# Recommendation tower: ids of the hot tables broadcast by transfer as 16-bit integers, dense features delivered turned, low parts of table chunks made in two pieces

### What does this kernel compute?

```python
e = jnp.stack([tbl_0[ids[:, 0]], tbl_1[ids[:, 1]], ..., tbl_25[ids[:, 25]]], axis=1)   # 512 x 26 x 128
combined = jnp.concatenate([dense[:, None, :], e], axis=1)                            # 512 x 27 x 128
inter = jnp.einsum('bnd,bmd->bnm', combined, combined)[:, TRIU_I, TRIU_J]             # 351 pairs
h = jnp.concatenate([dense, inter, dense], axis=1)                                    # 512 x 607
h = jnp.maximum(h @ W_top1 + b_top1, 0.0)                                             # 512
h = jnp.maximum(h @ W_top2 + b_top2, 0.0)                                             # 256
y = h @ W_top3                                                                        # 512 x 1
```

### What does the change do?

The host passes the hot ids as 16-bit integers; five transfers, one for each pair of tables, write them to 125 partitions each. The selecting matrix, the spreading matmuls, and the copies out of PSUM are gone; 15 warm-up transposes replace 5 + 5. The comparison that makes a one-hot reads 16-bit integers and writes the same floats. The host passes the dense features transposed, and they are loaded straight into `denseT`. The low part of a chunk is made in two instructions, for the first two blocks and for the others, with a one-hot ahead of each. The first load in the queue is now the broadcast of the first pair's ids, before the ids that the gathers need.

```diff
-WARM_UP = [5, 5]
+WARM_UP = 15
+LOW_CUT = 2
+def low_pieces(q):
+    ends = sorted({0, min(LOW_CUT, blocks_of(q)), blocks_of(q)})
+    return list(zip(ends, ends[1:]))
+def low_to(q, n=0):
+    return sum(len(low_pieces(i)) for i in range(q)) + n
...
-        hot_ids_all = sb("hot_ids_all", [HOT_P, HOT, BATCH])
+        hot_ids_all = sb("hot_ids_all", [HOT_P, HOT, BATCH], INT16)
...
+            def load_hot_ids(p):
+                at, n = slot(HOT_PAIRS[p][0]), len(HOT_PAIRS[p])
+                sp.dma_start(hot_ids_all[:, at:at + n, :].rearrange("p h b -> p (h b)"),
+                             hot_ids[at:at + n, :].rearrange("(o h) b -> o (h b)", o=1).broadcast_to(
+                                 [HOT_P, n * BATCH])).then_inc(hot_ids_loaded[p], 16)
...
-            sp.dma_start(hot_ids_int, hot_ids[:, :]).then_inc(hot_ids_loaded, 16)
+            load_hot_ids(0)
             sp.dma_start(ids_all[:, :, :], ids.rearrange("(p t) f -> p t f", t=TILES)).then_inc(ids_loaded, 16)
             for q in range(len(CHUNKS)):
+                p, a, b = CHUNKS[q]
+                if a == 0 and p >= 1:
+                    load_hot_ids(p)
                 load_hot(q)
                 if q == DENSE_AFTER:
-                    sp.dma_start(dense_rows[:, :, :], dense.rearrange("(p t) d -> p t d", t=TILES)).then_inc(
-                        dense_loaded, 16)
+                    sp.dma_start(denseT[:, :, :], dense_cols.rearrange("d (t b) -> d t b", b=P)).then_inc(dense_loaded, 16)
...
-            def spread_ids(p):
-                for h, f in enumerate(HOT_PAIRS[p]):
-                    last = nc.tensor.matmul(ids_spread[int(p == 1)][:, h, :], pick[:, slot(f), :], hot_ids_row[:, :],
-                                            start=True, stop=True)
...
-                    if c == 0:
-                        pe.wait_ge(lo_ready, q + 1)
+                    for n, (first, end) in enumerate(low_pieces(q)):
+                        if c == first:
+                            pe.wait_ge(lo_ready, low_to(q, n + 1))
...
-            warm_up(WARM_UP[0])
-            pe.wait_ge(pick_ready, 1)
-            pe.wait_ge(hot_ids_cast, 1)
-            spread_ids(0)
-            spread_ids(1)
-            warm_up(WARM_UP[1])
+            warm_up(WARM_UP)
             for q in range(len(CHUNKS)):
                 hot(q)
-                if q in SPREAD_AFTER:
-                    spread_ids(SPREAD_AFTER[q])
-                if q == DENSE_AFTER:
-                    for t in range(TILES):
-                        last = nc.tensor.transpose(dense_turned_at[:, t, :], dense_rows[:, t, :], ident[:, :])
...
             for q in range(len(CHUNKS)):
-                if q == 0:
-                    copy_ids(0, first=1)
                 hot_upper(q)
-                if q == 1:
-                    copy_ids(1)
                 if q in ACT_CHUNKS:
                     hot_onehot(q)
-                if q - 1 in SPREAD_AFTER:
-                    copy_ids(SPREAD_AFTER[q - 1])
...
                 if q == DENSE_AFTER + 1:
-                    nc.scalar.copy(denseT[:, :, :], dense_turned_at).then_inc(denseT_ready, 1)
-                    nc.scalar.copy(dense_hi[:, :, :], dense_turned_at).then_inc(dense_hi_ready, 1)
+                    act.wait_ge(dense_loaded, 16)
+                    nc.scalar.copy(dense_hi[:, :, :], denseT[:, :, :]).then_inc(dense_hi_ready, 1)
...
-            def hot_lower(q):
+            def hot_lower(q, first, end):
                 pair = len(HOT_PAIRS[CHUNKS[q][0]])
                 dve.wait_ge(hi_ready, q + 1)
+                nc.vector.tensor_sub(hot_lo[q % 2][:, 0:pair, first:end, :],
+                                     hot_rows[0:HOT_P, q % RING, 0:pair, first:end, :],
+                                     hot_hi[q % 2][:, 0:pair, first:end, :].bitcast(FP32)).then_inc(lo_ready, 1)
...
-                hot_onehots(q, range(1))
-                hot_lower(q)
-                hot_onehots(q, range(1, vec_blocks(q)))
+                for n, (a, b) in enumerate(low_pieces(q)):
+                    hot_onehots(q, range(n, n + 1))
+                    hot_lower(q, a, b)
+                hot_onehots(q, range(len(low_pieces(q)), vec_blocks(q)))
```

More of the change, by code:

```diff
@@ L8 @@
 INT32 = mybir.dt.int32
+INT16 = mybir.dt.int16
 ALU = mybir.AluOpType
@@ L45 @@
 EVENS, ODDS = (GROUPS + 1) // 2, GROUPS // 2
-WARM_UP = [5, 5]
+WARM_UP = 15
+LOW_CUT = 2
 DENSE_AFTER = 2
-SPREAD_AFTER = {1: 2, 3: 3, 5: 4}
 TURN_AFTER = {2: [(0, 0)], 3: [(0, 1)], 4: [(0, 2)], 5: [(0, 3)], 7: [(1, 0)], 8: [(1, 1)], 10: [(1, 2), (1, 3)]}
@@ L70 @@
 W_EARLY = 4
-W_SPARE = 3
 VEC_HOT = (2, HOT - 2)
@@ L115, in runs, with build @@
     return out
-def build(nc, ids, hot_ids, tables, dense, w1, b1, w2, b2, w3, out):
+def build(nc, ids, hot_ids, tables, dense_cols, w1, b1, w2, b2, w3, out):
     ctx = ExitStack()
@@ L131, in build @@
         rows = sb("rows", [P, ROW_SLOTS, GROUP, D])
-        dense_rows = sb("dense_rows", [P, TILES, D])
-        hot_ids_all = sb("hot_ids_all", [HOT_P, HOT, BATCH])
+        h1 = sb("h1", [P, H1])
+        hot_ids_all = sb("hot_ids_all", [HOT_P, HOT, BATCH], INT16)
         hot_rows = sb("hot_rows", [P, RING, 2, CHUNK_BLOCKS, D])
@@ L152, in build @@
         featT = [feat_even[:, :, :], feat_odd]
-        early = feat_even[0:HOT, :, :].rearrange("p b n -> p (b n)")
-        hot_ids_int = early[:, 0:BATCH].bitcast(INT32)
         dots = sb("dots", [P, STEPS, P])
@@ L163, in build @@
         w_dots_hi = sb("w_dots_hi", [P, STEPS, H1], FP32R)
-        before = w_dots_hi[0:HOT, W_SPARE:STEPS, :].rearrange("p k n -> p (k n)")
-        hot_ids_row = before[:, 0:BATCH]
-        pick = before[:, BATCH:BATCH + HOT * HOT_P].rearrange("p (h q) -> p h q", q=HOT_P)
         w_dots_lo = onehot[:, :, :, :].rearrange("p i h b -> p (i h b)")[:, 0:STEPS * H1].rearrange(
@@ L174, in build @@
         w3_all = sb("w3_all", [P, H2])
-        h1 = dense_rows[:, :, :].rearrange("p t d -> p (t d)")
         h1T = distance[:, 0, :].rearrange("p (k b) -> p k b", b=P)
@@ L191, in build @@
                    [gram[:, 2, :], gram[:, 3, :]]]
-        ids_spread = [gram[0:HOT_P, 0:2, :], turned[0:HOT_P, :, :, :].rearrange("p i g b -> p i (g b)")]
-        dense_turned_at = turned[:, 1, :, :]
         last_halves = [turned[:, h, 0:H1 // 2 // P, :].rearrange("p i b -> p (i b)") for h in range(2)]
@@ L198, in build @@
         ids_loaded = sem("ids_loaded")
[L199 to L203, removed]
+        hot_ids_loaded = [sem(f"hot_ids_loaded_{p}") for p in range(PAIRS)]
         dense_loaded = sem("dense_loaded")
@@ L229, in build @@
         dsum_lo_ready = sem("dsum_lo_ready")
-        dense_turned = sem("dense_turned")
-        denseT_ready = sem("denseT_ready")
         tile_dense = sem("tile_dense")
@@ L285, in load_hot @@
                 if q >= RING:
-                    sp.wait_ge(lo_ready, q - RING + 1)
+                    sp.wait_ge(lo_ready, low_to(q - RING + 1))
                 for h, f in enumerate(HOT_PAIRS[p]):
@@ L348, in warm_up @@
                     nc.tensor.transpose(h1_turned[:, 0, :], ident[:, :], ident[:, :])
-            def spread_ids(p):
-                if p >= 2:
-                    pe.wait_ge(ids_copied[0 if p == 2 else p - 1], 2 if p == 2 else 1)
-                for h, f in enumerate(HOT_PAIRS[p]):
-                    last = nc.tensor.matmul(ids_spread[int(p == 1)][:, h, :], pick[:, slot(f), :], hot_ids_row[:, :],
-                                            start=True, stop=True)
-                last.then_inc(ids_spread_done, 1)
             def hot(q):
@@ L389, in turn @@
                 if j % 2 == 1:
[L390 to L393, removed]
+                    if (t, j) != (0, 1):
                         pe.wait_ge(feat_act, ODDS * t + j // 2)
@@ L503, in _ @@
             pe.wait_ge(ident_ready, 1)
-            warm_up(WARM_UP[0])
-            pe.wait_ge(pick_ready, 1)
-            pe.wait_ge(hot_ids_cast, 1)
-            spread_ids(0)
-            spread_ids(1)
-            warm_up(WARM_UP[1])
+            warm_up(WARM_UP)
             for q in range(len(CHUNKS)):
                 hot(q)
-                if q in SPREAD_AFTER:
-                    spread_ids(SPREAD_AFTER[q])
-                if q == DENSE_AFTER:
-                    pe.wait_ge(ids_copied[1], 1)
-                    pe.wait_ge(dense_loaded, 16)
-                    for t in range(TILES):
-                        last = nc.tensor.transpose(dense_turned_at[:, t, :], dense_rows[:, t, :], ident[:, :])
-                    last.then_inc(dense_turned, 1)
                 for t, j in TURN_AFTER.get(q, []):
@@ L557, in _ @@
         def _(act):
[L558 to L562, removed]
             def zero_w(h):
@@ L581, in hot_onehot @@
                 first, pair = slot(HOT_PAIRS[p][0]), len(HOT_PAIRS[p])
-                act.wait_ge(ids_copied[p], 2 if p == 0 else 1)
+                act.wait_ge(hot_ids_loaded[p], 16)
                 n = ACT_CHUNKS.index(q)
@@ L663, in _ @@
```

(44 more changed lines are left out.)

### Where does the old version spend its time?

How to read it: one execution, slowest core, us unless ns; L and a number is a source line. 1 busy time by engine, 2 the same in 40 slices (tenths; PEclk the granted TensorE clock), 3 DMA queues, 4 the chain that set the end, 5 groups by cost and what they waited for, 6 DMA issues and landing times.

```text
span 118.2 us, 2509 instructions
## 1 busy us (share of the span) xinstructions
PE 110.8 (94%) x962; PEld 90.3 (76%) x962; DVE 86.4 (73%) x157; ACT 82.5 (70%) x150; POOL 71.9 (61%) x72
## 2 busy tenths in 40 slices
PE   4999999999999999999995998989999999999971
PEld 3677687688868788888794896689888888978950
DVE  6579859979985999999997899952886214097221
ACT  7778799999976886599995899916893070393110
POOL 2777877878787887787777777677777400000000
PEclk9999999999999999999999999999999999999997
DMA  1799999998989967521112122122122200000000
GB/s 41 172 230 256 249 254 268 250 250 209 223 173 264 217 131 182 182 60 44 44 44 72 44 50 67 44 50 62 49 50 51 60 0 0 6 0 0 0 0 1
DMA packets 8088, 12.86 MB, mean 109 GB/s; under 512 B 2790, under 2 KB 4308, under 8 KB 8077
## 3 DMA queue, kind: packets, MB, share of 16 engines
q1 hardware_dynamic: 6029, 8.52, 29.7%
q0 software_dynamic: 2048, 4.20, 14.9%
HBM read 12.71 MB, written 0.00 MB: 107 GB/s over the span
## 4 chain that ended last, share of the span: by engine, by line
PE 80%; DVE 14%; issue 2%; ACT 2%; DVEq 0%; ACTq 0%
PE gram L417 10%; PE gram L374 8%; PE gram L379 8%; PE layer L374 6%; PE h_turned L374 6%; PE layer L379 6%; PE h_turned L379 6%; PE turned L396 5%; DVE dots L758 4%; DVE dots L766 4%; PE h_turned L466 3%; PE layer L438 3%; PE layer L435 3%; PE layer L440 3%; PE gram L355 3%
## 5 line engine op out<-in xcount | busy, mean ns | idle before, releaser
L340 POOL DMA_INDIRECT rows<-in_tbl,ids_all x64 | 71.0, 1109 | 20.7 <-issue 19.2
L739 DVE TENSOR_SCALAR onehot<-hot_ids_all,row_no 125x1024 fp32r<-125x1024 f32 x41 | 29.0, 750 | 0.8 <-PE h_turned L379 0.7
L726 DVE TENSOR_TENSOR hot_lo<-hot_rows,hot_hi 125x1280 fp32r<-125x1280 f32 (+2 forms) x11 | 14.5, 1316 | 4.8 <-ACT hot_hi L575 4.8
L758 DVE COPY dots<-gram 27x224 f32<-27x224 f32 (+1 forms) x24 | 8.8, 366 | 7.2 <-PE gram L417 6.9
L575 ACT CAST hot_hi<-hot_rows 125x1280 fp32r<-125x1280 f32 (+2 forms) x11 | 12.5, 1137 | 1.4 <-DMA hot_rows<-in_tbl 1.4
L642 ACT ACTIVATE distance<-h_turned,b_col 128x128 f32<-128x128 f32 x12 | 3.4, 368 | 12.0 <-PE h_turned L460 12.0
L396 PE MATMUL turned<-ident,rows 128*128 128x128 f32 x64 | 9.7, 276 | 1.6 <-DMA rows<-in_tbl,ids_all 1.2
L374 PE MATMUL gram<-onehot,hot_hi 125*128 125x512 f32 x34 | 10.9, 402 | 0.0
L396 PEld LDWEIGHTS turned<-ident,rows 128*128 128x128 f32 x64 | 7.4, 140 | 4.3 <-DMA rows<-in_tbl,ids_all 1.7
L374 PE MATMUL layer<-onehot,hot_hi 125*128 125x512 f32 x24 | 10.6, 442 | 0.0
L379 PE MATMUL gram<-onehot,hot_lo 125*128 125x512 f32 x34 | 10.6, 391 | 0.0
(11 more groups left out here) (117 smaller groups left out, 223.5 us busy)
## 6 DMA issues: line engine op xcount, KB each, us to landing
hot_rows<-in_tbl SPq DMA_DIRECT2D x16, 280.0 KB
rows<-in_tbl,ids_all POOLq DMA_INDIRECT x64, 2.9
hot_rows<-in_tbl SPq DMA_DIRECT2D x4, 168.0 KB
hot_rows<-in_tbl SPq DMA_DIRECT2D x16, 32.5 KB
w_dense<-in_W_top SPq DMA_DIRECT2D x2, 256.0 KB, 8.3
w_mid<-in_W_top SPq DMA_DIRECT2D x1, 512.0 KB, 9.2
dense_rows<-in_r_dense_features SPq DMA_DIRECT2D x1, 256.0 KB, 5.4
hot_rows<-in_tbl SPq DMA_DIRECT2D x2, 112.0 KB
```

Source lines behind the costliest of these rows:

```text
L340: pool.indirect_dma_start(rows[:, n % ROW_SLOTS, i, :], None, tables[f], bass.IndirectOffsetOnAxis(ap=ids_all[:, t, f:f + 1], axis=0)).the ...
L726: nc.vector.tensor_sub(hot_lo[q % 2][:, 0:pair, 0:blocks_of(q), :], hot_rows[0:HOT_P, q % RING, 0:pair, 0:blocks_of(q), :], hot_hi[q % 2][ ...
L739: nc.vector.tensor_scalar(onehot[0:HOT_P, n % ONES, 0:pair], hot_ids_all[:, first:first + pair, :], row_no[:, LAYOUTS.index(BLOCKS[p]), a ...
L758: last = nc.vector.tensor_copy(dots_block(s, r), gram_block(s, r))
```

### How fast was the old version?

| | us |
|---|---|
| median of 3 runs | 120.75 (119.92 to 123.0) |
| the profiled execution, its own time | 120.05 |
| its span | 118.2 |
| PE busy | 110.8 (94%) |
| DVE busy | 86.4 (73%) |
| ACT busy | 82.5 (70%) |
| POOL busy | 71.9 (61%), of it 71.0 in 64 gather issues, mean 1.109 |
| one-hot on VectorE | 29.0 in 41, mean 0.750 |
| low part on VectorE | 14.5 in 11, mean 1.316 |

### What was predicted before the run?

The prediction took GpSimd's gather stream, with an unchanged 23.2 us tail, to set the end: 0.4 us later and 2.0 earlier, 1.6 less than 120.75, gives 119.2 us, between 117.2 and 121.1; TensorE's 3.0 us caps the gain near 117.7.

### What happened to the run time?

The kernel now needs 6.0% more time.

The changed kernel takes 128.07 us (126.87 to 129.45), the kernel before 120.45 us in the same comparison: a ratio of 1.0605, 95% interval 1.055 to 1.0661. It is slower by 6%. Some executions of a kernel run slower than the rest and show a lower granted clock; the ratios compare the fast ones alone, so they are not the quotients of the medians.

The account below looks back on a forecast made before the run.

Parts of the forecast that it names:

- The sum: End of the gather stream: 0.4 us later and 2.0 us earlier, 1.6 us less than 120.75, or 119.2 us.
- a chance of 0.10: The chance given to a kernel slower by over 2%; within 2% had 0.60, faster by over 2% 0.30.
- The 0.4 us: Start of GpSimd's gathers: their ids queue behind a 256 KB broadcast, up to 1 us at 250 GB/s, taken as 0.4 later.
- the forecast gain: The whole kernel: 1.6 us less than 120.75, by an earlier end of the gather stream.
- TensorE has about 3.0 us less to do: Hot stage: three id spreads (0.65 us each), four dense transposes (0.44 us) and a 0.6 us earlier start; mostly not reaching the end.
- TensorE's first one-hot product would start at 5.6 us: Start of the hot stage: the first one-hot product begins at roughly 5.6 us instead of 6.2, about 0.6 us earlier.
- Two low parts let the gathers run faster, by 2.0 us: GpSimd's gathers: shorter runs of one-hots on VectorE give back about 2 us of about 11 us lost over 64 issues.
- The rival: VectorE: 41 one-hots from 16-bit ids at about 1.1 us, not 0.75, add some 14 us; about 131 us; slower by over 2%: 0.10.

### Why was the prediction wrong?

The prediction was 119.2 us, within 117.2 and 121.1; the kernel took 128.07 us, 1.0605 of before.

**The main cause is the four later broadcasts of ids, which go into a transfer queue that was already full.** With these four left out, and everything else of the change in place, the kernel took 120.98 us, 0.9974 of before (0.9931 to 1.0016). The change adds 1.25 MB of reads to 12.7 MB, four fifths of it in those four broadcasts. In the kernel before, the transfer engines' busy share was already 0.98 to 1.09 from 10 to 26 us, at 232 to 269 GB/s; two of its stretches (start and end, busy us and instructions of PE, PEld, DVE, ACT and POOL, granted clock, busy share of the transfer engines, GB/s):

```profile
12.00:14.00 2.00, 2.00 (x9) 1.14 (x8) 2.00 (x4) 1.17 (x3) 1.70 (x2) 1.00 1.06 252
...
18.00:20.00 2.00, 2.00 (x11) 1.57 (x10) 2.00 (x4) 2.00 (x5) 1.53 (x2) 1.00 1.09 269
```

The loads behind the broadcasts land later. ScalarE starts to round chunk 3 of the table rows, the first of the second pair of tables, at 20.00 instead of 14.90 us, and chunk 9 at 52.62 instead of 44.99. The second delay, 7.6 us, is the size of the whole loss, and what it waits for is not table rows but the third piece of the first layer's weights, which ScalarE rounds just before: it landed at 52.1 instead of 44.4 us. The delay of chunk 3 alone is not the loss: with the ids written to 128 partitions its rows landed at 16.0 us instead of 20.0, the weight piece at 52.0 as late as ever, and the time was 126.26 us.

**How they are spread makes it worse.** A broadcast to 125 partitions had 4.9 packets in flight and signalled 6 times, and one to 128 had 8.0 and signalled 16 times. Added to the old kernel, where nobody reads them, five broadcasts to 125 partitions brought it to 129.16 us (1.0702) and five to 128 to 122.54 (1.0135). About 3.1 us of that difference passed in matmuls at the halved clock, behind a gap of TensorE that the second kernel doesn't have. In the changed kernel 128 partitions in place of 125 gave only 1.8 of the 7.6 us: 126.26 us, 1.0453. There the bytes and the order of the queue remain, and a queue that waited for the last ids before it issued the dense weights and what follows gave another 2.0 us (124.23, 1.0204). The two causes do not simply add up, and the runs don't give a share for each.

Point by point:

- *The sum counted the broadcast once, as a delay of 0.4 us at the start.* This is the step that failed. It asked when the first ids would land, and priced the transfer only there; the other four stood at nothing, without a reason. They were in the diff, and the page of before showed transfer engines that were busy for 9 tenths or more of almost every slice from 6 to 30 us. The added 1.25 MB at 250 GB/s are 5 us of queue, and with them the forecast should have given a slower kernel more than a chance of 0.10. The 5 us are no price, though: added to the old kernel they cost 1.9 us on 128 partitions (122.54 against 120.61) and 8.6 on 125 (129.16), so neither the size of the loss nor its dependence on 125 comes out of the bytes.
- *The 0.4 us were mis-sized as well.* The first gather started 1.93 us later (5.13 instead of 3.20 us). The estimate took the rate of all engines for a transfer that ran on five, but this is the smaller part: with 128 partitions the first gather still started at 4.65 us. With one broadcast the start was 2.0 us later (5.22) and the stream of gathers 1.3 us shorter (87.9 instead of 89.2), so the last gather came 0.7 us later, where the sum had it 1.6 us earlier. So without the four later broadcasts the forecast gain would not have come either (0.9974 of before), though the time would have stood within the range.
- *TensorE has about 3.0 us less to do, and this will not reach the end, since the gathered rows bind.* Of the 3.0 us, 2.4 are removed work, and they were sized rightly; 0.6 were an earlier start, which did not come. The mechanism held. With one broadcast alone TensorE waited 1.64 and 1.50 us for gathered rows inside the hot stage, and its last transposition of gathered rows waited at 95.73 us, as it had at 95.03 before. In the changed kernel itself the gathers no longer bind at the end: the last one is issued at 92.82 us, and TensorE comes for its rows only at 101.83.
- *TensorE's first one-hot product would start at 5.6 us.* It started at 6.51, since the first table rows, behind the broadcast, were not rounded before 6.5; in the old kernel the first one-hot product came at 6.21. No lead was won there at all.
- *Two low parts let the gathers run faster, by 2.0 us.* They did, by 1.6 us in the changed kernel (87.7 us from first to last instead of 89.2), and by 2.9 when only the pieces differed (86.9 against 89.8).
- *The rival: comparisons on 16-bit ids lose their rate, 131 us.* The time came nearer to this than to the forecast, for another reason: the comparison kept its rate, 748 ns and 750 before.
- *What the prediction did not have: TensorE's clock.* After its gaps at 16 to 22 us TensorE had a granted clock of 0.50 until about 27 us, and six pairs of matmuls took 5.4 us instead of 2.8. With the ids on 128 partitions the clock was at 0.50 too, from 20 to 22 us, behind a wait of 3.0 us for gathered rows. What the clock is worth in the 7.6 us no run here separates.

### What carries over to other kernels?

Before a matmul that spreads data over partitions is traded for a broadcast, look at the transfer row of the profile over the whole time of the new transfers. If it is full, the added bytes delay what is queued behind, whoever reads them; bytes divided by rate say that there is a price, and not how high it is (5 us by that sum, 1.9 to 8.6 measured here). Count the engines too: 128 partitions in place of 125 cost three partitions of space and made the difference between 129.2 and 122.5 us in one kernel here, and only 1.8 us in another. And where two streams end together, work taken from one of them buys nothing until the other moves.

### What did the runs show of the hardware that was not expected?

- A transfer's last signal can come long after the others. In the kernel before, the rows of chunk 9 gave 48 of their 60 signals by 35.0 us and the last at 40.7, which fits a part of the engines that lags far behind the rest, and only the last one counts. With the third weight piece it is plainer: in the kernel before, 40 of its 44 signals came by 37.1 us and the last four, as many as it has transfers, from 41.1 to 44.4; in the changed kernel with ids on 128 partitions 40 came by 44.2 us and the last four from 49.2 to 52.0. The section of the Trainium skill named above has a rule that could make this (few engines for outermost sizes such as 23, 19 or 17, always the lowest-numbered), and the weight pieces of this kernel have such sizes. The third has 18, 17, 16 and 15 rows, for which the rule gives 9, 1, 16 and 15 engines: 41 signals and three for the rest, which are the 44 of the trace. That these sizes cause the lag was not tried.
- The third weight piece landed at 52.0 to 52.1 us in four kernels that issued it up to 4.9 us apart, and at 39.8 us with one broadcast, earlier than before the change (44.4). Neither is explained by the runs, and since this piece holds the changed kernel up, it stays open how exactly the four broadcasts come to cost 7.6 us.
